# One fused Perceiver block: the attention step reordered on four engines

## The chip, the core and the metric

The kernel runs on one core of a Trainium2 chip. The metric is the device time of one execution in microseconds. Three runs of the kernel before took 1516.54, 1517.63 and 1518.15 us; the median is 1517.63 us. The execution that the profiler recorded took 1515.36 us, of which the trace spans 1513.6 us from the first to the last instruction. A core has five engines that run their own instruction lists and wait for each other by semaphores: TensorE (PE in the profile; its weight loads are PEld), VectorE (DVE), ScalarE (ACT), GpSimd (POOL) and SyncE (SP, which only issues DMAs here).

## The reference

The input is x with 32 batches of 32 tokens and 512 features, and a context of 32 batches with 257 rows of 384 features. Three residual parts follow one another:

```
x = x + cross_attention(layernorm(x), ctx)         # 16 heads, softmax over the 257 context rows
x = x + ssm(layernorm(x))                          # state-space scan over the 32 tokens of a batch
x = x + moe(layernorm(x))                          # top 2 of 8 experts, plus one shared expert
# ssm: delta = softplus(x @ Wd + bd);  B = x @ Wb + bb;  C = x @ Wc + bc;  A = -exp(A_log)
#      h = exp(delta * A) * h + (delta * x) * B ;  y = sum_n(h * C) + x * D_skip
```

## The kernel before, in words

A prologue normalises x and computes all queries. Then the function `each_slot` (L374 to L386) runs 40 steps, named (g, r) with r from 0 to 3. Step (g, r) serves batch b = 4g + r of the attention; four batches make one tile of 128 tokens. The groups g = 0 to 2 and 7 to 9 are written out, g = 3 to 6 are a loop on the chip. Attention runs in g = 0 to 7. The state-space part of a tile starts one group after its attention and goes on in the next, so that a step of g = 2 to 7 carries one batch of attention, and one quarter (128 of 512 features, called a block) of the state-space scan of an earlier tile. In g = 8 and 9 only state-space blocks and half of the shared expert are left. After that the experts' matmuls run, which load all expert weights.

Each engine has one `step` function, and the order in which a step's calls stand there is the order of its queue; no engine overtakes within its queue. What matters for the change:

- PE, in a step: transposes of the next batch's context (L1282), keys (L1296), at r = 2 the product for B and C (L1377), transposes of the previous batch's probabilities (L1326, L1332), values (L1304), at r = 2 the delta product (L1395), at r = 3 the transposes of the state-space output (L1349), scores in four blocks (L1314) and the previous batch's outputs (L1342, L1343). Scores use two banks in turn, S0 and S1, so the third and fourth block wait until ScalarE has taken the exponentials of the first and second.
- DVE: statistics of a later context batch (L718), additions over the 16 states (`state_add`, L778) and the output y (L812), the drive product delta*x*B (L818), context normalisation (L676), the maxima of the four score blocks (L836), the scan (L825), the division by the softmax sums (L858, L861), the product with C (L867). At r = 1 and r = 3 a residual sum with its normalisation is added (L842 or L872 to L676), at r = 2 the softplus chain (L854, L882 to L890).
- ACT: key copies (L1075), context copies (L1058), 16 decay exponentials (L1112), probability copies (L1066, L1068), value copies (L1082), the softmax exponentials (L1148), head copies (L1089), and at r = 2 the softplus functions Abs, Exp (L1152, L1154), Ln and Exp (L1168, L1171). A switch between functions of different tables inserts a table load.
- POOL: reciprocal square roots (L579), the query layout of the next batch (L596), one small product for the last context row (L618), and at r = 2 the DMA that spreads B and C over all partitions (L640) and the product du = delta*x (L645).

Softplus is computed as max(z, 0) + ln(1 + e) - (1 + e - 1 - e)/(1 + e) with e = exp(-|z|), so its chain passes twice between DVE and ACT.

## Time and profile before

| what | value |
|---|---|
| median of three runs | 1517.63 us |
| the profiled execution | 1515.36 us, span 1513.6 us |
| PE busy | 1267.8 us (84%) |
| DVE busy | 958.1 us (63%) |
| ACT busy | 741.0 us (49%) |
| POOL busy | 205.1 us (14%) |
| attention, groups of four steps in the loop | about 95.4 us each |
| chain that ended last | PE 62%, DVE 19%, issue 8%, ACT 5%, POOL 4% |

The shares are averages over parts with different limits: first steps with attention alone, then steps with state-space blocks, then state-space blocks alone, then 600 us of expert matmuls. So the profile is read by stage. A DVE that is busy 63% of the span is busy four fifths of the time in the loop.

### The profile page before, as it was taken

To read this page: it belongs to the slowest core of one execution; us is meant where nothing else is said; L and a number is where in the kernel's file an instruction comes from. 1 tells how busy PE (TensorE), PEld (TensorE's weight loads), DVE (VectorE), ACT (ScalarE), POOL (GpSimd) and SP (SyncE) were. 2 spreads that over 40 slices of the span, in tenths; PEclk is the share of its full clock that TensorE was granted. 3 is DMA by queue.
4 is the path that set the end of the run, shared out by engine and by line. 5 is a ranking of instruction groups with operands and counts; after the bars stand their busy time and mean duration, and the time that the engine had idled before them with its cause. 6 is when DMAs were issued, how large, how long until landed. Compare 5 with 4: busy or idle time off the path is not lost.

```text
span 1513.6 us, 19765 instructions
## 1 busy us (share of the span) xinstructions
PE 1267.8 (84%) x6502; PEld 963.1 (64%) x6503; DVE 958.1 (63%) x1395; ACT 741.0 (49%) x1741; POOL 205.1 (14%) x227
## 2 busy tenths in 40 slices
PE   2899988789787897878966568979999999999990
PEld 1466666566565666566644223429989998899980
DVE  7233358888787787888779893124546645476664
ACT  1244567566665666656754541013444544455550
POOL 5011112212222121221210003000000000000004
PEclk9999999999898998989986788999999999999995
DMA  5000020200202002020013103222546646367655
GB/s 206 21 21 22 22 77 11 78 22 12 77 10 77 21 11 76 10 77 11 1 56 116 56 0 118 97 84 84 161 147 206 185 145 186 122 205 230 187 158 184
DMA packets 134121, 135.90 MB, mean 90 GB/s; under 512 B 6530, under 2 KB 108212, under 8 KB 132916
## 3 DMA queue, kind: packets, MB, share of 16 engines
q1 hardware_dynamic: 129300, 106.21, 22.6%
q0 software_dynamic: 4768, 29.00, 5.2%
q8 instruction: 31, 0.51, 0.1%
q14 instruction: 22, 0.18, 0.0%
HBM read 122.47 MB, written 12.71 MB: 89 GB/s over the span
## 4 chain that ended last, share of the span: by engine, by line
PE 62%; DVE 19%; issue 8%; ACT 5%; POOL 4%; DMA 1%; DVEq 0%; POOLq 0%; ACTq 0%; SPq 0%
PE T L1474 10%; PE K L1474 9%; PE K L1296 7%; PE S L1482 7%; DVE work L825 7%; PE K L1304 6%; PE S L1314 3%; DVE work L778 2%; DVE work L867 2%; PE T L1360 2%; PE Y L1482 2%; PE K L1250 2%; PE K L1360 2%; DVE work L818 2%; PE R L1395 2%
## 5 line engine op out<-in xcount | busy, mean ns | idle before, releaser
L1296 PE MATMUL K<-work 128*128 128x257 f32 x768 | 191.0, 406 | 49.8 <-ACT work L1075 49.7
L978 DVE TENSOR_TENSOR w_part<-ffn,w_part 128x1536 fp32r<-128x1536 f32 x91 | 159.6, 1755 | 91.2 <-ACT w_part L1202 90.7
L1296 PEld LDWEIGHTS K<-work 128*128 128x128 f32 x768 | 151.4, 204 | 78.8 <-ACT work L1075 56.4
L1304 PE MATMUL K<-work 128*128 128x512 f32 x384 | 170.1, 592 | 0.0
L1474 PE MATMUL T<-xgT,w_part 128*128 128x256 f32 (+1 forms) x1056 | 157.4, 299 | 10.2 <-issue 6.8
L1474 PEld LDWEIGHTS T<-xgT,w_part 128*128 128x128 f32 x1056 | 150.0, 191 | 20.7 <-issue 12.4
L1112 ACT ACTIVATE work<-work 128x124 f32<-128x124 f32 x512 | 151.1, 385 | 12.3 <-DVE work L825 10.1
L1474 PE MATMUL K<-xgT,w_part 128*128 128x256 f32 (+1 forms) x1056 | 155.3, 296 | 0.0
L836 DVE TENSOR_REDUCE work<-S 128x1 f32<-128x257 f32 x128 | 53.6, 423 | 150.0 <-PE S L1314 149.0
L1202 ACT CAST w_part<-ffn 128x1536 fp32r<-128x1536 f32 x91 | 133.9, 1476 | 27.0 <-PE Y L1482 26.8
L1474 PEld LDWEIGHTS K<-xgT,w_part 128*128 128x128 f32 x1056 | 146.1, 190 | 0.0
L825 DVE TENSOR_TENSOR_SCAN work<-work 128x2048 f32<-128x2048 f32 x32 | 141.3, 4417 | 1.0 <-DVE work L818 0.5
L1482 PE MATMUL S<-w_part,hT 128*128 128x512 f32 x528 | 136.2, 394 | 0.0
L1304 PEld LDWEIGHTS K<-work 128*128 128x128 f32 x384 | 70.5, 190 | 76.9 <-issue 76.5
L1314 PE MATMUL S<-work 128*128 128x257 f32 x256 | 73.6, 412 | 49.3 <-ACT work L1148 49.3
L1219 ACT ACTIVATE shared<-T 128x320 f32<-128x320 f32 x88 | 38.5, 437 | 149.9 <-PE K L1474 149.9
L618 POOL TENSOR_TENSOR work<-work 128x128 f32<-128x128 f32 x32 | 51.2, 1601 | 404.3 <-DVE work L861 300.7
L1482 PEld LDWEIGHTS S<-w_part,hT 128*128 128x128 f32 x528 | 94.8, 188 | 16.3
L1148 ACT ACTIVATE work<-S,work 128x257 f32<-128x257 f32 x128 | 59.6, 470 | 83.4 <-DVE work L836 83.3
L1075 ACT ACTIVATE work<-K,par 128x257 f32<-128x257 f32 x128 | 61.2, 479 | 74.7 <-PE K L1296 74.0
L778 DVE TENSOR_TENSOR work<-work 128x1024 f32<-128x1024 f32 (+3 forms) x128 | 87.8, 686 | 4.2 <-DVE work L718 0.8
L669 POOL DMA_INDIRECT shared<-slot_outs,ffn x16 | 17.6, 1098 | 537.1 <-DMA slot_outs<-y_out 532.5
(207 smaller groups left out, 1933.2 us busy)
## 6 DMA issues: line engine op xcount, KB each, us to landing
ffn<-in_L_ffn_Wg SPq DMA_DIRECT2D x91, 256.0 KB, 2.9
ffn<-in_L_ffn_Wu SPq DMA_DIRECT2D x91, 256.0 KB, 3.2
ffn<-in_L_ffn_Wd SPq DMA_DIRECT2D x91, 256.0 KB, 3.7
work<-bc_scratch POOLq DMA_DIRECT2D x8, 2048.0 KB, 7.5
work<-in_ctx SPq DMA_DIRECT2D x32, 384.0 KB, 3.1
ffn<-slot_rows SPq DMA_DIRECT2D x9, 768.0 KB, 4.9
slot_outs<-y_out SPq DMA_DIRECT2D x8, 512.0 KB, 3.5
x_sb<-in_x SPq DMA_DIRECT2D x2, 1024.0 KB, 7.8
```

The costliest lines, as they stand in the source:

```text
L778: dve.tensor_tensor(dst, drive[:, 0:half, :], drive[:, half:2 * half, :], ALU.add).then_inc(sum_ready, 1)
L825: dve.tensor_tensor_scan(state.rearrange("p n t -> p (n t)"), decay.rearrange("p n t -> p (n t)"), drive.rearrange("p n t -> p (n t)"), 0. ...
L978: dve.tensor_tensor(w_part[:, c % WS, 1, :, :], w_raw[:, c % WS, :, :], w_part[:, c % WS, 0, :, :], ALU.subtract).then_inc(w_low, 1)
L1075: act.activation(kT[:, p, m, :], KV[m % 2][:, 0:N], ACT.Identity, bias=col["k_b"][:, m:m + 1]).then_inc(k_evac, 1)
L1112: act.activation(later(decay[:, n, :]), later(dt[:, m, :]), ACT.Exp, scale=A_sb[:, m, n:n + 1]).then_inc(decay_ready, 1)
L1202: act.copy(w_part[:, c % WS, 0, :, :], w_raw[:, c % WS, :, :]).then_inc(w_high, 1)
L1296: ins = mm(KV[m % 2][:, 0:N], k_w_sb[:, c, m * P:(m + 1) * P], ctxT[:, p, c, 0:N], start=(c == 0), stop=(c == CB - 1))
L1304: ins = mm(KV[n % 2][:, :], ctxT[:, p, c, n * P:(n + 1) * P], v_w_sb[:, c, :], start=(c == 0), stop=(c == CB - 1))
L1314: mm(SC[m % 2][:, 0:N], q_diag[:, p, m, :, :].rearrange("p h t -> p (h t)"), kT[:, p, m, :], start=True, stop=True).then_inc(s_done, 1)
L1360: ins = mm(dst[n % 2][0:rows, :], w[:, k, at:at + rows], qT[:, k, cols], start=(k == 0), stop=(k == DB - 1))
L1474: ins = mm(dst[c % 2][:, 0:width], w_part[:, c % WS, a, i, k * P:(k + 1) * P], xgT[:, b, k, 0:width], start=(k == 0 and a + b == 0), stop= ...
L1482: ins = mm(DBK[t][0:rows, :], hT[:, c % 3, a, at:at + rows], w_part[:, c % WS, b, 2, :], start=(c == 0 and a + b == 0), stop=(c == NI - 1 ...
```

## The change

Five things move; what is computed stays the same.

- PE: the first two score blocks stand right behind the keys, the other two behind the transposes of the previous probabilities; values come after them. On DVE the maxima come in two pairs, on ACT the exponentials in two pairs, with the probability copies between them. The decay exponentials on ACT now stand behind the exponentials.
- Softplus: at r = 2 the chain goes to the end of `one_plus`; Ln, Exp and the rest run in r = 3, between the two pairs of exponentials (ACT) and of maxima (DVE). The product du moves from POOL to DVE. At r = 3 the drive product stands behind the residual sum.
- The product with C (`read_block`) moves from the end of a step to the start of the next.
- B and C are spread by two DMAs of half the size, C at r = 3 and B at r = 2, with semaphores of their own.
- ACT's tables are loaded by explicit instructions: one set that has Exp and Ln is loaded at the start and stays, another for Silu is loaded around the shared expert's blocks.

In the following order listings a row is a line of the kernel, the operation and output<-input by the program's names; S, K, T, Y and R are PSUM banks, `work` is the SBUF area of the attention stage. Line numbers are those of each kernel's own file.

PE in one attention step before: keys (K, 257 wide), probability transposes (T, Y), values (K, 512 wide), then all four score blocks (S):

```order
L1282 MATMUL T<-ident,work 128x128 x6
L1296 MATMUL K<-work 128x257 x12
L1326 MATMUL T<-ident,work 128x128 x8
L1332 MATMUL Y<-ident,work 32x128 x4
L1304 MATMUL K<-work 128x512 x6
L1314 MATMUL S<-work 128x257 x4
```

And PE in the same step now:

```order
L1350 MATMUL T<-ident,work 128x128 x6
L1364 MATMUL K<-work 128x257 x12
L1382 MATMUL S<-work 128x257 x2
L1394 MATMUL T<-ident,work 128x128 x8
L1400 MATMUL Y<-ident,work 32x128 x4
L1382 MATMUL S<-work 128x257 x2
L1372 MATMUL K<-work 128x512 x6
```

The scores stand in two pairs ahead of the values, with the probability transposes between the pairs.

ACT before, from the exponentials of a step r = 2 (L1148) through softplus with its two table loads to the decay exponentials of step r = 3 (L1112):

```order
L1148 ACTIVATE work<-S,work 128x257 x4
L1152 ACTIVATE work<-work 128x512
L1154 ACTIVATE work<-work 128x512
L1089 COPY featT<-Y 32x4x32 x4
L1168 ACT_TABLE_LOAD
L1168 ACTIVATE work<-work 128x512
L1171 ACT_TABLE_LOAD
L1171 ACTIVATE work<-work 128x512
L1075 ACTIVATE work<-K,par 128x257
L1058 ACTIVATE work<-T,par 128x256 x3
L1075 ACTIVATE work<-K,par 128x257 x3
L1112 ACTIVATE work<-work 128x4x31 x16
```

And ACT now, from the end of r = 2 to the decay exponentials of r = 3 (L1162); L1167 are the exponentials, L1116 and L1118 the probability copies, L1179 and L1182 Ln and Exp of softplus:

```order
L1174 ACTIVATE work<-work 128x512
L1139 COPY featT<-Y 32x4x32 x4
L1125 ACTIVATE work<-K,par 128x257
L1108 ACTIVATE work<-T,par 128x256 x3
L1125 ACTIVATE work<-K,par 128x257 x3
L1167 ACTIVATE work<-S,work 128x257 x2
L1116 COPY work<-T 128x512 x2
L1118 COPY work<-Y 32x512
L1179 ACTIVATE work<-work 128x512
L1182 ACTIVATE work<-work 128x512
L1167 ACTIVATE work<-S,work 128x257 x2
L1162 ACTIVATE work<-work 128x4x31 x16
```

Ln and Exp no longer stand ahead of the key copies (L1125) of r = 3, but behind them; both table loads are gone, and the decay exponentials went from ahead of the probability copies to behind all four exponentials.

DVE before, from the scan of a step r = 2 to the statistics and first addition of r = 3:

```order
L825 SCALAR_TENSOR_TENSOR work<-work 128x2048
L854 TENSOR_TENSOR work<-R,par 128x512
L858 RECIPROCAL work<-work 128x4
L861 TENSOR_SCALAR work<-work 128x257 x4
L867 TENSOR_TENSOR work<-work 128x2048
L882 TENSOR_SCALAR work<-work 128x512
L884 SCALAR_TENSOR_TENSOR work<-work 128x512
L887 TENSOR_TENSOR work<-work 128x512
L888 SCALAR_TENSOR_TENSOR work<-work 128x512
L890 TENSOR_TENSOR work<-work 128x512
L718 BN_STATS work<-work 128x6 x2
L778 TENSOR_TENSOR work<-work 128x1024
```

DVE now, in r = 3: the first pair of maxima (L814), the end of softplus with du (L864 to L869), the second pair, the residual sum (L841 to L776), and the division (L819, L822):

```order
L814 TENSOR_REDUCE work<-S 128x1 x2
L864 TENSOR_TENSOR work<-work 128x512
L865 SCALAR_TENSOR_TENSOR work<-work 128x512
L867 TENSOR_TENSOR work<-work 128x512
L869 TENSOR_TENSOR work<-work,qT 128x512
L814 TENSOR_REDUCE work<-S 128x1 x2
L841 TENSOR_TENSOR x_sb<-x_sb,R 128x512
L771 BN_STATS work<-x_sb 128x6
L774 BN_AGGR work<-work 128x2
L776 TENSOR_SCALAR work<-work 128x1
L819 RECIPROCAL work<-work 128x4
L822 TENSOR_SCALAR work<-work 128x257 x4
```

The last three operations of softplus went from the end of r = 2 into the middle of r = 3, where they stand ahead of the second pair of maxima.

The diff, cut to its core. Lines with a plus are new or moved; the lines that they replace are the `step` functions shown above.

```diff
+def spread(at, loaded):
+    pool.dma_start(BC[:, at:at + NS, :].rearrange("p n t -> p (n t)"),
+                   bc_dram[at:at + NS, :].rearrange("n t -> (n t)").unsqueeze(0).to_broadcast([P, NS * P])
+                   ).then_inc(loaded, 16)
...
+    if r == 3 and one:
+        at_least(pool, read_ready, (g - 1) * DB)
+    if attend:
         if not is_int(b, B - 1):
             query_diag(b + 1, 1 - r % 2)
             last_column(b + 1, 1 - r % 2)
+    if r == 3 and one:
+        spread(NS, C_loaded)
...
+    if r == 3 and two:
+        rstd(brstd[:, 1, :], bvar[:, 1, :], 1, P, bvar_ready[1], brstd_ready[1], g - 1)
     if r == 2 and one:
...
+        at_least(pool, drive_ready, (g - 1) * DB)
         pool.wait_ge(bc_stored, g * 16)
     if attend:
         last_row(b, r % 2)
...
     if r == 2 and one:
...
+        spread(0, B_loaded)
...
+def read_block(h, m):
+    dve.wait_ge(state_ready, h * DB + m + 1)
+    dve.wait_ge(C_loaded, (h + 1) * 16)
+    dve.tensor_tensor(drive, state, BC[:, NS:, :], ALU.mult).then_inc(read_ready, 1)
...
+def one_plus(h):
+    dve.wait_ge(pexp_done, h + 1)
+    dve.tensor_scalar_add(dt_one, dt_exp, 1.0).then_inc(one_ready, 1)
+    dve.wait_ge(one_ready, h + 1)
+    dve.scalar_tensor_tensor(dt_exp, dt_one, 1.0, dt_exp, ALU.subtract, ALU.subtract).then_inc(dt_chain, 1)
+def softplus(h):
+    dve.wait_ge(dt_chain, h * 3 + 1)
+    dve.wait_ge(inv_exp, h + 1)
+    dve.tensor_tensor(dt_exp, dt_exp, dt_one, ALU.mult).then_inc(dt_chain, 1)
+    dve.scalar_tensor_tensor(dt, dt_pre, 0.0, dt, ALU.max, ALU.add).then_inc(dt_chain, 1)
+    dve.wait_ge(dt_chain, h * 3 + 3)
+    dve.tensor_tensor(dt, dt, dt_exp, ALU.subtract).then_inc(dt_ready, 1)
+    dve.wait_ge(dt_ready, h + 1)
+    dve.tensor_tensor(du, dt, qT[:, :, bass.ds(h * P, P)], ALU.mult).then_inc(du_ready, 1)
...
+    before = last_block(g, r, one, two)
+    now = ssm_block(g, r, one, two)
     if ahead:
         context_stats(b + 2, g * 2 + (r // 2 + 1), p)
...
     if before:
         h, m = before
         n = h * DB + m + 1
...
+        read_block(h, m)
+    if before:
         if m == 0:
             at_least(dve, ssm_done, h)
...
+        for i in range(SUM_STEPS):
+            if i == 0:
+                dve.wait_ge(read_ready, n)
+                if ahead:
+                    dve.wait_ge(cs_done, (b + 3) * NT)
+            else:
+                dve.wait_ge(sum_ready, (n - 1) * SUM_STEPS + i)
             state_add(n, i)
+            if i == 0 and ahead:
+                context_moments(b + 2, p)
+            if i == 1 and ahead:
+                context_var(b + 2, p)
...
+    elif ahead:
+        dve.wait_ge(cs_done, (b + 3) * NT)
+        context_moments(b + 2, p)
+        context_var(b + 2, p)
+    if attend:
+        maxima(b, p, (0, 1))
+    if r == 3 and one:
+        softplus(g - 1)
+    if attend:
+        maxima(b, p, (2, 3))
+    if now and r != 3:
+        drive_block(*now)
+    if r == 1 and one:
+        first_sum(g - 1)
+    if r == 3 and two:
+        second_sum(g - 2)
+    if attend:
+        softmax_scale(b, p)
+    if r == 1 and one:
+        first_norm(g - 1)
+    if r == 3 and two:
+        second_norm(g - 2)
+    if now and r == 3:
         drive_block(*now)
     if ahead:
         context_normalise(b + 2, p)
...
+    if r == 2 and one:
+        pre_softplus(g - 1)
     if now:
         scan_block(*now)
     if r == 2 and one:
...
+        one_plus(g - 1)
...
+def table(no):
+    act.add_instruction(mybir.InstLoadActFuncSet(name=nc.get_next_instruction_name(),
+                                                 engine=mybir.EngineType.Activation, act_func_set_id=no))
...
+def exponentials(b, p, blocks):
+    for m in blocks:
+        act.wait_ge(max_ready, b * DB + m + 1)
+        act.activation(prob[:, p, m, :], SC[m % 2][:, 0:N], ACT.Exp, bias=neg_max[:, p, m:m + 1],
+                       accum_out=prob_sum[:, p, m:m + 1]).then_inc(exp_done, 1)
+def second_softplus(h):
+    at_least(act, du_ready, h)
+    act.wait_ge(one_ready, h + 1)
+    act.activation(dt, dt_one, ACT.Ln).then_inc(ln_done, 1)
+    act.wait_ge(ln_done, h + 1)
+    act.wait_ge(dt_chain, h * 3 + 1)
+    act.activation(dt_one, dt, ACT.Exp, scale=-1.0).then_inc(inv_exp, 1)
...
+    if attend:
+        at_least(act, pT_done[NT], b - 1)
+        at_least(act, lp_ready, b - 1)
+        exponentials(b, p, (0, 1))
+        if not is_int(b, 0):
+            prob_out(b - 1, 1 - p)
+    if r == 3 and one:
+        second_softplus(g - 1)
+    if attend:
+        exponentials(b, p, (2, 3))
+    elif is_int(b, B):
+        prob_out(B - 1, (B - 1) % 2)
     if now:
         decay_exp(*now)
     if attend:
...
         for n in range(NT):
             value_out(b, p, n)
...
     if r == 2 and one:
...
+        first_softplus(g - 1)
     if attend:
         if not is_int(b, 0):
             heads_out(b - 1)
     elif is_int(b, B):
...
         heads_out(B - 1)
...
+    blocks = due_blocks(g, r)
+    if blocks:
+        table(SILU_SET)
+    for c in blocks:
         shared_silu(c)
+    if blocks:
+        table(EXP_LN_SET)
...
+def scores(b, p, blocks):
     pe.wait_ge(qd_ready, b + 1)
...
+    for m in blocks:
...
     if attend:
+        scores(b, p, (0, 1))
         if not is_int(b, 0):
             prob_transpose(b - 1, 1 - p)
...
+        scores(b, p, (2, 3))
+    elif is_int(b, B):
+        prob_transpose(B - 1, 1)
...
+    if attend:
+        values(b, p)
     if r == 3 and two:
         pe.wait_ge(ssm_ready, (g - 1) * DB)
         at_least(pe, pre_ready, g if one else TT)
         turn(lambda m: yT[:, m, :], ssm_done)
     if attend:
...
         if not is_int(b, 0):
             outputs(b - 1, 1 - p)
     elif is_int(b, B):
...
         outputs(B - 1, 1)
```

## Rows read from the trace of the kernel before

**Rows 1.** Stretches: busy us (instructions) of each engine, PE clock granted, DMA share, GB/s
```profile
424.00:520.00 96.00, 79.08 (x400) 59.66 (x400) 77.26 (x114) 60.93 (x174) 20.28 (x20) 0.93 0.11 38
788.00:910.00 122.00, 69.96 (x213) 37.97 (x213) 109.40 (x100) 57.08 (x152) 7.07 (x7) 0.75 0.14 53
```
**Rows 2.** Chain of waits: start us, us, engine, tile, line, count
```profile
84.78 1.13 PE S L1314 x4
...
236.84 1.13 PE S L1314 x4
...
330.09 2.07 PE S L1314 x4
...
369.50 3.57 PE R L1395 x32
...
403.52 1.14 PE S L1314 x4
...
711.73 1.89 PE S L1314 x4
...
797.90 1.23 DVE work L778
```
**Rows 3.** Timeline, ACT and PE: start us, us, instruction, [idle before <-releaser]
```profile
385.18 1.28 ACT L1168 ACT_TABLE_LOAD   x1 [1.57 <-DVE work L882]
...
389.69 5.21 PE L1296 MATMUL K<-work 128*128 128x257 f32 x12 [7.82 <-ACT work L1075]
...
425.45 2.05 PE L1314 MATMUL S<-work 128*128 128x257 f32 x4 [4.49 <-ACT work L1148]
```
**Rows 4.** Timeline of DVE, from a step r = 3 into r = 0
```profile
402.27 0.86 DVE L836 TENSOR_REDUCE work<-S 128x1 f32<-128x257 f32 x2 [2.77 <-PE S L1314]
404.23 0.88 DVE L836 TENSOR_REDUCE work<-S 128x1 f32<-128x257 f32 x2 [1.10 <-PE S L1314]
405.03 4.41 DVE L825 TENSOR_TENSOR_SCAN work<-work 128x2048 f32<-128x2048 f32 x1
...
410.60 2.29 DVE L867 TENSOR_TENSOR work<-work 128x2048 f32<-128x2048 f32 x1
412.81 0.68 DVE L872 TENSOR_TENSOR x_sb<-x_sb,R 128x512 f32 x1
...
415.43 0.55 DVE L676 TENSOR_SCALAR work<-x_sb,work 128x512 f32 x1 [0.67 <-POOL work L579]
416.01 1.02 DVE L718 BATCH_NORM_STATS2 work<-work 128x6 f32<-128x384 f32 x2
...
421.24 2.28 DVE L818 TENSOR_TENSOR work<-work 128x2048 f32<-128x2048 f32 x1
```
**Rows 5.** Timeline of ACT in the same two steps
```profile
402.81 0.48 ACT L1148 ACTIVATE work<-S,work 128x257 f32<-128x257 f32 x1 [0.42 <-DVE work L836]
...
413.60 4.72 ACT L1112 ACTIVATE work<-work 128x124 f32<-128x124 f32 x16
418.22 1.05 ACT L1066 COPY work<-T 128x512 f32<-128x512 f32 x2
```
**Rows 6.** Timeline of PE in the same stretch
```profile
407.82 5.37 PE L1296 MATMUL K<-work 128*128 128x257 f32 x24
...
414.34 5.32 PE L1304 MATMUL K<-work 128*128 128x512 f32 x12
```
**Rows 7.** Timeline of ACT in the prologue
```profile
24.78 1.28 ACT L1048 ACT_TABLE_LOAD   x1 [24.78 <-PE T L1241]
```
**Rows 8.** Timeline of DVE behind the attention
```profile
842.60 0.69 DVE L887 TENSOR_TENSOR work<-work 128x512 f32<-128x512 f32 x1 [3.32 <-ACT work L1171]
...
848.08 0.35 DVE L812 SCALAR_TENSOR_TENSOR work<-qT,par,work 128x128 f32<-128x128 f32 x1
```
**Rows 9.** DVE groups by shape, 356 to 452 us: count, busy us, mean ns, idle before
```profile
L812 DVE SCALAR_TENSOR_TENSOR work<-qT,par,work 128x128 f32<-128x128 f32 x4 | 3.6, 907 | 0.6 <-DVE work L778 0.5
```

**Rows 10.** The page's DMA issues: tile, queue, count, KB each, us to landing
```profile
work<-bc_scratch POOLq DMA_DIRECT2D x8, 2048.0 KB, 7.5
```

More of the change, by code:

```diff
@@ L786, in tile_of, with drive_block, scan_block @@
                 return v[:, bass.ds(g, 1), :].rearrange("p a d -> p (a d)")
+            def drive_block(h, m):
+                dve.wait_ge(du_ready, h + 1)
+                dve.wait_ge(B_loaded, (h + 1) * 16)
+                dve.tensor_tensor(drive, BC[:, 0:NS, :], du[:, m, :].unsqueeze(1).to_broadcast([P, NS, P]),
+                                  ALU.mult).then_inc(drive_ready, 1)
+            def scan_block(h, m):
+                dve.wait_ge(decay_ready, (h * DB + m + 1) * NS)
+                dve.wait_ge(drive_ready, h * DB + m + 1)
+                dve.tensor_tensor_scan(state.rearrange("p n t -> p (n t)"), decay.rearrange("p n t -> p (n t)"),
+                                       drive.rearrange("p n t -> p (n t)"), 0.0, ALU.mult, ALU.add).then_inc(state_ready, 1)
@@ new lines, in softmax_scale, with first_sum @@
+            def softmax_scale(b, p):
+                dve.wait_ge(exp_done, (b + 1) * DB)
+                dve.reciprocal(prob_inv[:, p, :], prob_sum[:, p, :]).then_inc(inv_ready, 1)
+                dve.wait_ge(inv_ready, b + 1)
+                for m in range(DB):
+                    dve.tensor_scalar(prob[:, p, m, :], prob[:, p, m, :], prob_inv[:, p, m:m + 1], None,
+                                      ALU.mult).then_inc(prob_ready, 1)
+            def first_sum(h):
+                dve.wait_ge(yt_done, h + 1)
+                dve.tensor_tensor(tile_of(x_sb, h), tile_of(x_sb, h), R0[:, :], ALU.add).then_inc(x1_ready, 1)
+                dve.wait_ge(const_ready, 2)
+                dve.wait_ge(x1_ready, h + 1)
+                tile_stats(0, h)
@@ L791, in step @@
                 ahead = attend and not (isinstance(b, int) and b >= B - 2)
+                before = last_block(g, r, one, two)
+                now = ssm_block(g, r, one, two)
                 if ahead:
                     context_stats(b + 2, g * 2 + (r // 2 + 1), p)
-                    dve.wait_ge(cs_done, (b + 3) * NT)
-                before = last_block(g, r, one, two)
                 if before:
@@ L863, in step @@
-                if now:
-                    h, m = now
-                    dve.wait_ge(state_ready, h * DB + m + 1)
-                    dve.tensor_tensor(drive, state, BC[:, NS:, :], ALU.mult).then_inc(read_ready, 1)
-                if r == 3 and two:
-                    h = g - 2
-                    dve.wait_ge(ssm_done, h + 1)
-                    dve.tensor_tensor(tile_of(x_sb, h), tile_of(x_sb, h), R0[:, :], ALU.add).then_inc(x2_ready, 1)
-                    dve.wait_ge(const_ready, 2)
-                    dve.wait_ge(x2_ready, h + 1)
-                    tile_stats(1, h)
-                    dve.wait_ge(brstd_ready[1], h + 1)
-                    normalise(n_tok, tile_of(x_sb, h), bmv[:, 1, 0:1], brstd[:, 1, :], w_ready)
@@ L1306, in values @@
                     ins.then_inc(v_done, 1)
-            def scores(b, p):
+            def scores(b, p, blocks):
                 pe.wait_ge(qd_ready, b + 1)
-                for m in range(DB):
+                for m in blocks:
                     pe.wait_ge(k_evac, b * DB + m + 1)
@@ L1402, in step @@
                 if attend:
-                    scores(b, p)
                     if not is_int(b, 0):
@@ L1406, in step @@
                 elif is_int(b, B):
-                    prob_transpose(B - 1, 1)
                     outputs(B - 1, 1)
```

124 lines of the change are left out of this document (34 added, 90 removed).

## The prediction

> **What bounds the kernel now.** I read first the busy times by stretch, then the chain of waits, then the timelines of the engines in one turn of the loop. In a loop turn of 96 us DVE is busy 77.3 us and PE 79.1 us, and ACT 60.9 us; the granted clock is 0.93 [rows 1]. No engine is full, so the order of waits decides. The chain shows the period: the second score pair of a batch marks a step, and from 330.09 to 425.45 us, one group, 95.4 us pass [rows 2]; from 330.09 to 711.73 are four groups, again 95.4 each. PE works without a gap from that pair to the end of the values: 403.52 [rows 2] to 414.34 + 5.32 = 419.66 [rows 6], 16.1 us, or 17.0 with the first pair. Four steps of PE with the extra products of r = 1 and r = 2 are some 75 us, so PE idles about 20 us per group, in two kinds of places. At r = 2 it waited 7.82 us for a key copy, since ACT had a table load and the softplus functions ahead of it; the 12 key matmuls behind took 5.21 us [rows 3], as long as 24 take elsewhere [rows 6], so they ran at the lower of the clock's two levels (1.2 GHz). And before the third score block it waited 4.49 us for an exponential [rows 3], because DVE came to the maxima late.
>
> DVE's own list per step [rows 4]: scan 4.4; statistics, additions and output 5.0 (416.01 to 421.24, less a short wait); drive 2.2; product with C 2.3; the four maxima 1.7; division 1.2 (end of the scan, 409.44, to 410.60); context normalisation about 0.8 (two of 384, scaled from the 0.55 of one of 512). That is 17.6; r = 1 and r = 3 add a residual sum of 1.95 (412.81 to 415.43, less its wait of 0.67) and 0.55, r = 2 and r = 3 share softplus. Some 80 us per group: DVE is the engine nearest its limit, and what the change can win is DVE's and PE's idle time.
>
> **The new period, step by step.** I put 0 at DVE's first maximum. The second pair of maxima starts 1.96 us later (402.27 to 404.23) and is done at 2.8; this handover over ACT and PE stays. From the scan to the next step's first maximum DVE now does scan, statistics, C product and additions: 4.4 + 2.3 + 5.0 = 11.7 us in every step.
>
> ACT starts the first exponential at 0.54 (402.81) [rows 5] and has two at about 1.55; then come the three probability copies, 1.05 for two and half of that for the third, until 3.2; the second pair until 4.25; then the decay exponentials, 4.72 [rows 5], until 9.0. The scan can start at 9.1. Before, the decays stood ahead of the exponentials and never held the scan here, so this is a new wait.
>
> - r = 0: DVE alone would be at the scan at 2.8 + 2.2 + 1.2 + 0.8 = 7.0; it waits for the decays until 9.1. 9.1 + 11.7 = 20.8.
> - r = 1: with the residual sum and its normalisation 2.8 + 2.2 + 1.95 + 1.2 + 0.55 + 0.8 = 9.5, no wait for decays. 21.2.
> - r = 2: the softplus sum hides in the wait; 9.1, then the two operations of `one_plus`, 1.1. 21.9. PE's delta product (3.57 [rows 2]) ends near 5.9, before DVE needs it at 7.0. Both table loads (1.28 each [rows 3]) and the wait of 7.82 are gone.
> - r = 3: DVE waits behind the first pair for ACT: exponentials and copies until 3.2, Ln and Exp of 512 elements at about 0.6 each, handover: 4.6. Queued behind this wait are the second maxima, so also the second exponentials and the decays. Softplus with du, four operations of 0.69 [rows 8], until 7.35; second pair 8.2; residual sum 10.15; division 11.35; normalisation 11.9; drive 14.1; context 14.9. The decays are done at about 13.7. 14.9 + 11.7 = 26.6. PE gets the next context only at 14.9; with transposes, keys and first score (0.7 + 5.2 + 0.5) it is ready at 21.3, so it does not hold DVE.
>
> Sum 90.5. PE's score pairs behind an idle time can run at the lower level: 2.05 against 1.13 us, so I add 0.9 for one pair per group: 91.4 against 95.4, 4.0 us less. In r = 0 to 2 PE reaches the first score 2 to 3.6 us before DVE, so PE is off the path by that.
>
> Costs that I put at nothing: du on DVE is in the sum (0.69), and POOL's list gets shorter. C's DMA goes out early in r = 3 and is first read a step later, 20 us; B's is read about 25 us after its issue. The undivided DMA landed in 7.5 us [rows 10], so both stay hidden; a late one would cost its lateness once per group.
>
> **The ledger**, by the second score pair. Prologue: the first table load of 1.28 [rows 7], which held the transposes that feed the queries, goes; and the pair of batch 0 stands ahead of the values, 5 us: 84.78 [rows 2] becomes 78.5. In groups 0 and 1 there is little state-space work and PE is the bound; with scores split, no wait for exponentials is left: one step of 13.9 (17.0 without a previous batch's outputs and transposes, 4.0 of rows 2 and 6, plus 0.9 of waiting for the exponential), four of 17.0, 19.1 and 20.6 for r = 1 (three small products more) and r = 2 (delta) of group 1, and 25.5 for its r = 3 (the walk above without the residual sum). Together 147.1, so batch 8 moves from 236.84 to 225.6: 11.2 us gained, of which 5 are the pair's new place; in the later steps DVE's maxima, and not the values, are on the path, so they stay won. Group 2: 93.3 to 91.4, 13.1 in all. Four loop groups: 16.0 more, 29.1 at 711.73. From there to the first addition of (8, 0) at 797.90 were 86.2 us; now -1.25 + 20.8 + 21.2 + 20.0 + 20.8 + 0.5 = 82.1 (the last two steps have no context to prepare): 33.2. Behind the attention, DVE has 109.4 of 122 us [rows 1] and keeps its list; what goes there is the softplus wait of 3.32 us [rows 8], now covered by the C product and additions: 36.5. The experts' stretch has the same code and shifts as a whole. 1515.4 - 36.5 = 1478.9; the median lies 2.3 above the profiled execution, so 1481 us. The unshown handovers can be 0.5 us off per step either way, 12 us over 24 full steps: 1470 to 1493.
>
> **Rivals.**
> *PE loses its clock (slower).* Place: PE in r = 0 to 2. Now nearly every step has an idle time of 1.5 to 4 us ahead of the third score block and one near 4.5 at r = 3, instead of one of 7.8. For it: 4.49 and 7.82 us were followed by the lower level, and behind the attention, with PE busy 70 of 122 us, the mean clock is 0.75 [rows 1]. Against it: PE's share in the loop does not fall. The three steps need 17.4, 18.5 and 21.6 us of PE at full rate; at a mean of 0.78 that is 22.3, 23.7 and 27.7, and PE, not DVE, sets them: with r = 3 100.3 per group, 4.9 more than before, 29 over six groups, less the 14.5 won outside them: 1532. It decides from a mean of about 0.80 down, where the result is slower.
> The Trainium skill, TensorE: Matmul & The Clock Gate, What's actually happening, says that the lower level is the default and that activity releases the higher one. By that rule many short idle times could be worse than one long one; the trace agrees as to 7.82 and 4.49 us and shows nothing of many short ones.
>
> *New waits on ACT eat the loop's gain.* The decays stand last in a queue of exponentials and copies, and r = 3 strings maxima, softplus and maxima over three engines. For it: DVE already waits 2 us in r = 0 and 2 and 3.7 in r = 3 in my walk. If each step takes 1.0 us more, the groups win nothing (95.4): 36.5 - 24 = 12.5 us, 1505.
>
> *DVE gets shorter.* The output y took 907 ns in the loop [rows 9] and 0.35 us behind the attention [rows 8], where POOL has no query layout to write. POOL's layout waits for a variance that now stands behind the second addition instead of the first, so y could fall ahead of it, with the maxima, which read PSUM, beside it: 4 x 0.55 = 2.2 us per group, 13 over six: 1468.
> The Trainium skill, GPSIMD Engine Reference, Specifications, says that GpSimd shares its SBUF interfaces with VectorE and that they collide where a VectorE instruction has two SBUF inputs. The two durations agree; by the rule y is short if POOL comes later.
>
> **How the numbers follow.** Forecast 0.62; shorter DVE 0.13; waits on ACT 0.15; clock 0.06; something unforeseen that leaves no change 0.04. A difference under 0.2% (3 us) can't be told from none. The forecast, the shorter DVE and most of the third are faster: 0.88; within 0.2% 0.04; slower, with a part of the third, 0.08. The range goes from 1462 to 1506, and leaves out the clock case and the ends of the others.
>
> **What would show it.** Right: groups of 90 to 92 us in the loop; in r = 3 an idle time of 3 to 4 us on DVE ended by ACT's Exp; the scan of r = 0 and 2 held about 2 us by decays; no table load between 60 and 800 us; PE's wait at the keys of r = 3 gone. Wrong: PE, and not DVE, on the chain ahead of the first score pair; a granted clock under 0.85 in the loop; DVE waiting for a B or C DMA; groups over 94 us.

## The result, and the profile after

The changed kernel takes 1457.03 us (median of four runs, 1455.71 to 1461.11). The kernel before, run beside it on the same chip, took 1517.09 us (1515.61 to 1518.15). The ratio is 0.9609, with a 95% interval from 0.9588 to 0.9631. So it is 60 us faster, where 36.5 were forecast, and the time lies 5 us below the range. The profiled execution took 1455.71 us, its span is 1453.9 us.

| the prediction's ledger, second score pair of a batch | before | forecast | after |
|---|---|---|---|
| batch 0 | 84.78 | 78.5 | 78.45 |
| batch 8 | 236.84 | 225.6 | 222.56 |
| batch 12 | 330.09 | 317.0 | 308.03 |
| batch 28 | 711.73 | 682.6 | 663.28 |
| first addition of (8, 0) on DVE | 797.90 | 764.7 | 741.66 |

The markers of after, from the timelines of PE and DVE (start, duration, engine, line, operation, in brackets the idle time before and what ended it):

```profile
78.45 1.13 PE L1382 MATMUL S<-work 128*128 128x257 f32 x4 [0.77 <-ACT work L1167]
222.56 1.98 PE L1382 MATMUL S<-work 128*128 128x257 f32 x4 [3.63 <-ACT work L1167]
308.03 1.13 PE L1382 MATMUL S<-work 128*128 128x257 f32 x4 [1.21 <-ACT work L1167]
663.28 1.13 PE L1382 MATMUL S<-work 128*128 128x257 f32 x4 [1.26 <-ACT work L1167]
...
741.66 2.74 DVE L784 TENSOR_TENSOR work<-work 128x1024 f32<-128x1024 f32 x4
```

The prologue came out as forecast. Everything that was missed lies between 80 and 742 us: 3.0 us by batch 8, 5.9 more in group 2, 10.3 more in the four loop groups (88.8 us each on average, where 91.4 were forecast and 95.4 had been), 3.7 behind them. After that 3.5 us more are gained, where 3.3 were forecast.

By stretch (length, then busy us and instructions of PE, PEld, DVE, ACT and POOL, granted clock, DMA share, GB/s), a turn of the loop and the stretch behind the attention, against [rows 1]:

```profile
398.00:486.00 88.00, 77.27 (x401) 58.84 (x402) 76.04 (x113) 58.09 (x173) 12.83 (x20) 0.96 0.12 42
728.00:852.00 124.00, 73.30 (x235) 38.37 (x234) 112.90 (x103) 62.07 (x173) 6.94 (x11) 0.77 0.14 52
```

The work is nearly the same as before (DVE 76.0 against 77.3 us, PE 77.3 against 79.1), but it fits into 88 us instead of 96. DVE is now busy 86% of a turn instead of 80%, and the clock is granted at 0.96 instead of 0.93. The chain of waits shows the same shift: PE's share falls from 62% to 54%, and DVE's rises from 19% to 26%.

```profile
PE 54%; DVE 26%; issue 10%; ACT 7%; POOL 2%; DMA 1%; DVEq 0%; POOLq 0%; ACTq 0%; SPq 0%
```

The table of waits (engine, tile and line that waits, what it waits for, us in total, times, longest) shows the largest change in one row. First before, then after:

```profile
DVE work L836 <- PE S L1314: 149.0, 62, 13.2
```

```profile
DVE work L814 <- PE S L1382: 94.8, 36, 9.8
```

DVE waited 149.0 us for scores before its maxima, and now waits 94.8, some 70 of it in the first eight batches, where PE is the bound. These 54.2 us are not the whole account. DVE's waits for POOL's reciprocal square roots fell from 16.4 to 2.0 us and its busy time from 958.1 to 947.1, and new waits came in: 13.3 us for the decays ahead of the scan and 6.3 for the first Exp of softplus. The wait that the prediction named at r = 2, PE's 7.82 us for a key copy [rows 3], is gone.

The walk by steps can be read on DVE. This is its timeline in after from r = 3 to r = 1 (maxima L814, scan L803, additions L784, output y L899, end of softplus L864, residual sum L841):

```profile
369.64 1.27 DVE L899 SCALAR_TENSOR_TENSOR work<-qT,par,work 128x128 f32<-128x128 f32 x1 [0.16 <-DVE work L784]
370.84 0.74 DVE L814 TENSOR_REDUCE work<-S 128x1 f32<-128x257 f32 x2
375.18 0.69 DVE L864 TENSOR_TENSOR work<-work 128x512 f32<-128x512 f32 x1 [3.59 <-ACT work L1182]
...
378.94 0.69 DVE L841 TENSOR_TENSOR x_sb<-x_sb,R 128x512 f32 x1 [0.23 <-PE R L1417]
...
385.81 4.41 DVE L803 TENSOR_TENSOR_SCAN work<-work 128x2048 f32<-128x2048 f32 x1
...
396.42 0.35 DVE L899 SCALAR_TENSOR_TENSOR work<-qT,par,work 128x128 f32<-128x128 f32 x1
396.69 0.75 DVE L814 TENSOR_REDUCE work<-S 128x1 f32<-128x257 f32 x2
398.65 0.88 DVE L814 TENSOR_REDUCE work<-S 128x1 f32<-128x257 f32 x2 [1.21 <-PE S L1382]
...
405.22 4.42 DVE L803 TENSOR_TENSOR_SCAN work<-work 128x2048 f32<-128x2048 f32 x1 [1.36 <-ACT work L1162]
...
412.88 1.23 DVE L784 TENSOR_TENSOR work<-work 128x1024 f32<-128x1024 f32 x1
...
415.77 1.25 DVE L899 SCALAR_TENSOR_TENSOR work<-qT,par,work 128x128 f32<-128x128 f32 x1
416.95 0.74 DVE L814 TENSOR_REDUCE work<-S 128x1 f32<-128x257 f32 x2
```

In r = 3 the scan starts 14.97 us after the first maximum (370.84 to 385.81); 14.9 were forecast, and the wait for ACT's Exp is 3.59 us, as the walk had it. The residual sum behind it waits 0.23 us for PE's transposes, which the walk does not name. In r = 0 the scan starts at 8.53 (396.69 to 405.22), not at 9.1. And from a scan to the next first maximum 10.88 us pass where y takes 0.35 us, and 11.73 where it takes 1.25; the prediction had 11.7 everywhere.

### The profile page after: what moved, and what is told of

It reads as the page before. It is cut to its first block, busy times and chain, and to the rows that moved or that the text cites. A ratio compares the mean times of both kernels' runs of the same rounds, so it can differ in the third digit from the quotient of the medians.

```text
span 1453.9 us, 19772 instructions
## 1 busy us (share of the span) xinstructions
PE 1254.9 (86%) x6502; PEld 958.9 (66%) x6503; DVE 947.1 (65%) x1403; ACT 719.1 (49%) x1726; POOL 162.7 (11%) x227
## 3 DMA queue, kind: packets, MB, share of 16 engines
q1 hardware_dynamic: 129300, 106.21, 23.4%
## 4 chain that ended last, share of the span: by engine, by line
PE 54%; DVE 26%; issue 10%; ACT 7%; POOL 2%; DMA 1%; DVEq 0%; POOLq 0%; ACTq 0%; SPq 0%
PE T L1544 10%; PE K L1544 10%; PE S L1552 8%; DVE work L803 6%; PE K L1372 5%; DVE work L809 5%; PE K L1364 4%; DVE work L784 4%; ACT work L1162 3%; DVE work L797 2%; PE S L1382 2%; PE Y L1552 2%; PE K L1318 2%; PE S L1529 2%; ACT work L1167 2%
## 5 line engine op out<-in xcount | busy, mean ns | idle before, releaser
L1364 PE MATMUL K<-work 128*128 128x257 f32 x768 | 181.0, 393 | 0.0
L1162 ACT ACTIVATE work<-work 128x124 f32<-128x124 f32 x512 | 151.0, 385 | 26.7 <-DVE work L803 20.1
L803 DVE TENSOR_TENSOR_SCAN work<-work 128x2048 f32<-128x2048 f32 x32 | 141.4, 4420 | 14.0 <-ACT work L1162 13.3
L814 DVE TENSOR_REDUCE work<-S 128x1 f32<-128x257 f32 x128 | 51.4, 420 | 95.5 <-PE S L1382 94.8
L1552 PEld LDWEIGHTS S<-w_part,hT 128*128 128x128 f32 x528 | 94.8, 188 | 16.3
L1125 ACT ACTIVATE work<-K,par 128x257 f32<-128x257 f32 x128 | 61.3, 479 | 78.8 <-PE K L1364 78.3
L1167 ACT ACTIVATE work<-S,work 128x257 f32<-128x257 f32 x128 | 59.3, 467 | 80.5 <-DVE work L814 80.5
L580 POOL TENSOR_TENSOR work<-work,neghalf 128x2 f32<-128x2 f32 (+2 forms) x49 | 36.7, 749 | 476.2 <-DVE work L733 272.9
L784 DVE TENSOR_TENSOR work<-work 128x1024 f32<-128x1024 f32 (+3 forms) x128 | 83.7, 654 | 5.0 <-DVE work L809 0.9
L1059 DVE TENSOR_TENSOR h_full<-shared,K 128x320 f32<-128x320 f32 x88 | 42.7, 485 | 63.1 <-ACT shared L1287 62.8
```

The source lines that it names most:

```text
L784: dve.tensor_tensor(dst, drive[:, 0:half, :], drive[:, half:2 * half, :], ALU.add).then_inc(sum_ready, 1)
L803: dve.tensor_tensor_scan(state.rearrange("p n t -> p (n t)"), decay.rearrange("p n t -> p (n t)"), drive.rearrange("p n t -> p (n t)"), 0. ...
L1162: act.activation(later(decay[:, n, :]), later(dt[:, m, :]), ACT.Exp, scale=A_sb[:, m, n:n + 1]).then_inc(decay_ready, 1)
L1167: act.activation(prob[:, p, m, :], SC[m % 2][:, 0:N], ACT.Exp, bias=neg_max[:, p, m:m + 1], accum_out=prob_sum[:, p, m:m + 1]).then_inc(ex ...
L1364: ins = mm(KV[m % 2][:, 0:N], k_w_sb[:, c, m * P:(m + 1) * P], ctxT[:, p, c, 0:N], start=(c == 0), stop=(c == CB - 1))
L1552: ins = mm(DBK[t][0:rows, :], hT[:, c % 3, a, at:at + rows], w_part[:, c % WS, b, 2, :], start=(c == 0 and a + b == 0), stop=(c == NI - 1 ...
```

## The experiments

All kernels were timed in three rounds against the kernel before (1516.85 to 1517.68 us). "Changed kernel" is the one predicted. It was timed again beside the experiments:

> The changed kernel once more, beside the next three on the same chip. Expected 1457 us, loop groups of 87.9 and 89.8 us in turn.

Measured: 1457.69 us, ratio 0.9619 [0.9602, 0.9635]. The time came as expected, the pattern did not: the loop groups took 88.6 to 89.0 us each. Differences below are taken from this value.

### Where y stands against POOL's query layout

POOL's layout product (L597) waits for a variance that DVE computes (`context_var`). It is moved ahead of or behind its place, which moves the layout against y:

```diff
 state_add(n, i)
-if i == 0 and ahead: context_moments(b + 2, p)
-if i == 1 and ahead: context_var(b + 2, p)
+if i == 0 and ahead: context_moments(b + 2, p); context_var(b + 2, p)
```

> The changed kernel with one DVE instruction moved: the context variance stands directly behind the first addition, as in the kernel before, so POOL may write its query layout earlier, against the output y. Theory (a part of the unforeseen gain is that y mostly starts ahead of POOL's layout): y takes 0.9 us or more in all steps with attention instead of in half of the loop's alone; 0.6 to 0.9 us more in some 15 steps, 9 to 13 us slower than the changed kernel, about 1468. Rival (the steps are set by ACT's decays or by PE, and y's length is hidden): under 3 us, 1457 to 1460.

Measured: 1467.19 us, ratio 0.9674 [0.9658, 0.9691], 9.5 us slower.

```diff
-if i == 1 and ahead: context_var(b + 2, p)
 ...
 dve.scalar_tensor_tensor(yT[:, m, :], ...)     # y
+if ahead: context_var(b + 2, p)
```

> The changed kernel with the context variance behind y. Theory: POOL's layout then always comes after y, y takes 0.35 us in all steps, so the 8 loop steps in which it took 1.25 us lose 0.9 each: 7 us less, about 1450. Rival (hidden anyway): 1456 to 1458.

Measured: 1446.36 us, ratio 0.9537 [0.9521, 0.9553], 11.3 us faster, where 7 were expected. POOL's timeline in after, beside the two rows of y shown above, then POOL and DVE with the variance last:

```profile
369.71 1.05 POOL L597 TENSOR_TENSOR work<-qT,work 128x512 f32<-128x512 f32 x1
...
396.48 1.21 POOL L597 TENSOR_TENSOR work<-qT,work 128x512 f32<-128x512 f32 x1
```

```profile
413.42 0.35 DVE L897 SCALAR_TENSOR_TENSOR work<-qT,par,work 128x128 f32<-128x128 f32 x1
...
414.59 1.07 POOL L597 TENSOR_TENSOR work<-qT,work 128x512 f32<-128x512 f32 x1
```

In the 16 steps of the loop in after, POOL starts 0.04 to 0.07 us behind y. At 369.64 y took 1.27 us and POOL 1.05; at 396.42 y took 0.35, and POOL 1.21 instead of 1.05. One of the two waits inside its own record; which one is read from the durations, since the starts lie the same way both times. In the six other steps with a layout POOL starts 0.15 to 0.20 us behind y, and y is always short. With the variance last POOL starts 1.17 to 1.21 us behind y, and y takes 0.35 in every step. With the variance first, POOL starts 0.25 to 0.42 us ahead, and y takes 0.91 to 1.03. Wherever y is long, in both kernels, it ends 0.15 us after POOL's layout. So the length of y is set by which of the two engines is first, and by how much. This is the rule of the Trainium skill, SBUF — State Buffer, section "SBUF: two separate sides": VectorE with two SBUF inputs and a GpSimd instruction that reads SBUF share a port pair that whoever starts first holds for its whole instruction. The trace agrees, with the numbers above.

In after 14 of the 24 steps between a scan and the next maxima have the short y and 10 the long one; in after_again it is 12 and 12, and 12 long ones at 0.9 us each are most of the 11.3 us. The eight times of the changed kernel lie within 5.4 us, the four with the variance last within 1.0. That fits an order that falls anew in each execution, but only two executions were traced.

The result with the variance first is a less clean test, and its match with the expected 9 to 13 us is in part luck. There the variance also stands ahead of the second addition, and from the first addition to y 3.00 to 3.16 us pass instead of 2.78 to 2.91: some 5 of the 9.5 us, summed over 22 steps, are not y's. From a scan to the next first maximum 11.5 to 11.7 us pass there (1.1 more behind r = 2, for `one_plus`), and in two steps DVE waits 1.64 us more for ACT's first Exp.

### Softplus one place earlier at r = 3, and the wait behind it

```diff
+if r == 3 and one: second_softplus(g - 1)
 exponentials(b, p, (0, 1))
 prob_out(b - 1, 1 - p)
-if r == 3 and one: second_softplus(g - 1)
```

> The changed kernel with softplus' Ln and Exp on ACT in r = 3 ahead of the first pair of exponentials instead of behind the probability copies. Theory (DVE is the path, and in r = 3 it waits 3.6 us for this Exp): the wait goes, r = 3 shrinks by 3.5 us in each of 7 groups, 24 us less, about 1433. Rival (the wait only moves: PE or the decays are late next in r = 3, or the next context): r = 3 shrinks by under 1.5 us, 1447 or more.

Measured: 1455.78 us, ratio 0.96 [0.9584, 0.9616]: 1.9 us, not 24, and the two intervals overlap. The theory fell. DVE's timeline shows that the wait only moved, from softplus to the residual sum (L841):

```profile
467.06 0.69 DVE L841 TENSOR_TENSOR x_sb<-x_sb,R 128x512 f32 x1 [3.93 <-PE R L1417]
```

The sum needs PE's transposes of the state-space output, and those stand behind the values in PE's queue. The row at 378.94 in after, 0.23 us for the same transposes, already showed that this wait was near. So another kernel moves these transposes ahead of the values as well:

```diff
 scores(b, p, (2, 3))
+if r == 3 and two: turn(yT, ssm_done)
 values(b, p)
-if r == 3 and two: turn(yT, ssm_done)
```

> The changed kernel with Ln and the second Exp ahead of the first exponentials at r = 3, and with PE's transposes of the state-space output ahead of the values; the variance stays behind the second addition. Theory: the two waits of r = 3 stand one behind the other (ACT's Exp at 3.6 us, then PE's transposes behind the values at 3.9), so only both moves together pay: about 3.5 us per group over six groups, 20 us: 1437 us, and what the variance behind y adds (11 us) stands beside it. Rival: r = 3 has a third wait behind these (decays or the next keys), and the gain beside the variance is under 8 us: 1449 to 1456 us.

Measured: 1434.32 us, ratio 0.9448 [0.943, 0.9466]: 23.4 us faster. Two waits stood one behind the other, and only both moves together pay. With the variance behind y as a third edit:

> The changed kernel with three moves: the context variance behind y, softplus' Ln and Exp ahead of the first exponentials in r = 3, and in r = 3 PE's transposes of the state-space output ahead of the values instead of behind them (the run before showed that DVE then waits for these). Theory: r = 3 shrinks by 3.9 us in 7 groups, 27 us, on top of the 11 of the variance: about 1419. Rival (the wait moves on again, to the decays or the next context): 1440 to 1446.

Measured: 1428.0 us (1426.62 to 1428.37), ratio 0.9407 [0.9391, 0.9423]. This version beats both kernels: some 90 us under the kernel before, 30 under the changed one, 9 short of what the theory had. On top of the two moves before, the variance gave 6.3 us and not the 11 that it gave alone. DVE's and PE's timeline of it, in r = 3 and in the r = 0 behind it:

```profile
448.63 1.55 DVE L864 TENSOR_TENSOR work<-work 128x512 f32<-128x512 f32 x1 [0.17 <-ACT work L1182]
...
452.93 0.68 DVE L841 TENSOR_TENSOR x_sb<-x_sb,R 128x512 f32 x1
...
470.62 0.75 DVE L814 TENSOR_REDUCE work<-S 128x1 f32<-128x257 f32 x2
473.10 0.42 DVE L814 TENSOR_REDUCE work<-S 128x1 f32<-128x257 f32 x1 [1.73 <-PE S L1382]
```

```profile
471.87 2.05 PE L1382 MATMUL S<-work 128*128 128x257 f32 x4 [3.73 <-ACT work L1167]
```

Both waits of r = 3 are gone (0.17 us, and none). What is left is in r = 0: PE is now 3.73 us early for the third score block, and the pair behind that idle time takes 2.05 instead of 1.13 us, the lower level of the clock. It is so in five of the groups.

### One part of the change undone

Scores: PE's order of before (probability transposes, values, then all four score blocks), the rest as changed.

```diff
-scores(b, p, (0, 1)); prob_transpose(b - 1, 1 - p); scores(b, p, (2, 3)); values(b, p)
+prob_transpose(b - 1, 1 - p); values(b, p); ...; scores(b, p, (0, 1, 2, 3))
```

> The changed kernel with PE's order of before: values behind the probability transposes, then all four score blocks, then the outputs; everything else as changed. Theory (the scores' place is needed for the rest, since ACT's value copies now stand behind the decays): PE may start the next keys only when the values are copied, about 9 us after the first maximum, and must then do keys, transposes, values and at r = 2 the small products before the next score; some 9 us more per group and 0.9 in each early step, 1505 to 1520, most of the gain gone. Rival (DVE alone sets the steps): up to 5 us slower, 1457 to 1462.

Measured: 1593.96 us, ratio 1.0504 [1.0487, 1.0522]: 136 us slower than the changed kernel, where some 50 to 60 were expected, and slower than the kernel before. The timelines of DVE and PE show why:

```profile
393.45 0.96 DVE L682 TENSOR_SCALAR work<-work 128x384 f32<-128x384 f32 x2
...
413.74 0.86 DVE L814 TENSOR_REDUCE work<-S 128x1 f32<-128x257 f32 x2 [7.61 <-PE S L1382]
```

```profile
394.46 1.54 PE L1350 MATMUL T<-ident,work 128*128 128x128 f32 x6 [0.21 <-DVE work L682]
...
413.10 1.03 PE L1382 MATMUL S<-work 128*128 128x257 f32 x4
```

In the kernel before, DVE normalised the next context ahead of the maxima of this batch. In the changed kernel it does so behind them. With scores last, the two engines therefore take turns: PE gets a context at 394.46 and has its scores only 18.6 us later, DVE waits, computes the maxima, and only then normalises the next context. A group takes 105.8 us, and DVE's waits for scores add up to 233.8 us instead of 94.8. The theory had PE wait for the value copies; PE waited 13.3 us for these in the whole run, and 67.1 for DVE's normalised context. So, as these timelines read, the new place of the scores is what the rest of the new order stands on; the normalisation was not moved by itself.

Decays: those of r = 0 to 2 back ahead of the softmax exponentials on ACT.

```diff
+if now and r != 3: decay_exp(*now)
 exponentials(b, p, (0, 1))
 ...
-if now: decay_exp(*now)
+if now and r == 3: decay_exp(*now)
```

> The changed kernel with the decay exponentials of r = 0 to 2 ahead of the softmax exponentials, where they stood before; r = 3 as changed. ACT is idle 2.4 to 2.9 us ahead of the first exponential there, the 16 decays take 4.7. Theory: the exponentials start 1.8, 2.35 and 2.15 us later in r = 0, 1 and 2; r = 0 gets back most of it, since the scan no longer waits 1.36 us for decays, r = 2 a part (0.76), r = 1 nothing; about 0.4 + 2.4 + 1.4 = 4.2 us per group, 25 over six, and up to 1 us more for each third and fourth score block that falls to the lower clock level behind a longer idle time: 1480 to 1500 us. Rival: the decays fit into ACT's idle time, and the scan's wait in r = 0 and r = 2 goes: 2.1 us per group less, 1444 us.

Measured: 1520.67 us, ratio 1.0028 [1.0015, 1.0041]: 63 us slower, the whole gain of the change, where 1480 to 1500 us were expected. ACT, PE and DVE at r = 1:

```profile
437.27 4.71 ACT L1162 ACTIVATE work<-work 128x124 f32<-128x124 f32 x16
441.88 0.46 ACT L1167 ACTIVATE work<-S,work 128x257 f32<-128x257 f32 x1
```

```profile
442.57 1.63 PE L1384 MATMUL S<-work 128*128 128x257 f32 x4 [4.71 <-ACT work L1167]
...
444.85 6.12 PE L1374 MATMUL K<-work 128*128 128x512 f32 x12
```

```profile
436.45 0.74 DVE L814 TENSOR_REDUCE work<-S 128x1 f32<-128x257 f32 x2
443.35 0.42 DVE L814 TENSOR_REDUCE work<-S 128x1 f32<-128x257 f32 x1 [6.15 <-PE S L1384]
```

The first exponential starts 5.4 us after the first maximum instead of 0.53. I had taken 2.35 us from the idle time of ACT in after. As I read the rows, the delay feeds itself: PE idles 4.71 us, its next matmuls run at the lower level (values 6.12 instead of 5.32), so the next keys and their copies on ACT come later too, and with them the decays. Groups of the loop take 97.7 to 99.1 us.

Softplus: the whole chain back in r = 2.

```diff
 if r == 2 and one: first_softplus(g - 1)          # ACT
+if r == 2 and one: second_softplus(g - 1)
 if r == 2 and one: one_plus(g - 1)                # DVE
+if r == 2 and one: softplus(g - 1)
```

> The changed kernel with the whole softplus chain back in r = 2 (Ln and the second Exp on ACT behind the first Exp, the last three DVE operations and du behind one_plus); all else changed. Theory: the split pays. At r = 2 DVE then waits about 1.4 us for Ln and Exp and does four operations of 0.69 more, 4.1 us per group later; at r = 3 the 3.6 us wait for ACT goes, but a part of it comes back as a wait of the residual sum for PE's transposes behind the values, as it did when Ln alone was moved ahead. So r = 3 gains next to nothing, and six groups cost 24 to 32 us: 1481 to 1489 us. Rival: the split only moves the work, since r = 3 gets shorter by as much as r = 2 gets longer: 1453 to 1460 us.

Measured: 1496.91 us, ratio 0.9881 [0.9853, 0.9909]: 39 us slower. The theory had direction and place right, and its size by 8 us too small. DVE at the end of r = 2 and in r = 3, and PE in r = 3:

```profile
464.88 0.69 DVE L864 TENSOR_TENSOR work<-work 128x512 f32<-128x512 f32 x1 [2.41 <-ACT work L1181]
...
485.85 0.69 DVE L841 TENSOR_TENSOR x_sb<-x_sb,R 128x512 f32 x1 [7.00 <-PE R L1416]
```

```profile
476.33 2.05 PE L1381 MATMUL S<-work 128*128 128x257 f32 x4 [5.52 <-ACT work L1166]
478.18 7.08 PE L1371 MATMUL K<-work 128*128 128x512 f32 x12
```

The wait of r = 3 does not go, it doubles: the residual sum waits 7.00 us for the transposes behind the values, which take 7.08 us behind an idle time of 5.52.

Product with C: back at the end of its own step.

```diff
-read_block(h, m)          # at the start of the next step
+read_block(*now)          # behind the scan
```

> The changed kernel with the product with C back at the end of its own step, ahead of the next step's statistics; all else changed. Theory: DVE does the same operations between the scan and the next maxima in either place, and nothing that it waits for changes, so the move was worth nothing: 1454 to 1461 us. Rival: the move pays, since the statistics stand between the scan and the product and cover a handover, or since the product frees the drive buffer or C later or earlier: over 1464 us, or under 1451 us where it cost something.

Measured: 1457.58 us, ratio 0.9617 [0.9601, 0.9633], the same as the changed kernel. This move was worth nothing, as the prediction's sum had it.

### The tables, from both sides

The explicit table loads are taken out of the changed kernel, and put into the kernel before:

```diff
-table(EXP_LN_SET) ... table(SILU_SET) ...
```

> The changed kernel without the explicit table loads, so that the automatic ones come back, two around Ln in each r = 3 and one that holds the first transposes. Theory: DVE's wait for softplus in r = 3 grows by two loads, 2.56 us, in 7 groups, plus 1.3 in the prologue: 19 us slower, about 1476. Rival (hidden behind the wait for other work): under 5 us, 1457 to 1462.

Measured: 1476.28 us, ratio 0.9729 [0.9713, 0.9745], 19 us slower than the changed kernel. ACT and DVE in r = 3:

```profile
380.43 1.28 ACT L1174 ACT_TABLE_LOAD   x1
381.73 0.63 ACT L1174 ACTIVATE work<-work 128x512 f32<-128x512 f32 x1
382.46 1.28 ACT L1177 ACT_TABLE_LOAD   x1
```

```profile
384.49 0.69 DVE L864 TENSOR_TENSOR work<-work 128x512 f32<-128x512 f32 x1 [6.29 <-ACT work L1177]
```

> The kernel before with the explicit table loads alone. Theory: at r = 2 the chain over ACT loses two loads, 2.56 us, in 8 groups, and the prologue 1.3: 22 us faster than before, about 1495. Rival (only ACT idles more): under 5 us, 1512 to 1517.

Measured: 1494.47 us, ratio 0.9847 [0.983, 0.9863], 23 us faster than the kernel before. PE's wait for the key copy at r = 2, 7.82 us in [rows 3], is now:

```profile
381.69 4.92 PE L1311 MATMUL K<-work 128*128 128x257 f32 x12 [5.26 <-ACT work L1083]
```

Two loads are gone, and the wait is 2.56 us shorter, twice 1.28. The two loads of r = 3 put back into the changed kernel lengthen DVE's wait by 2.70 (3.59 to 6.29). The Trainium skill, ScalarE: Activation LUTs, section "What ACT_TABLE_LOAD costs", states 1283 ns for a load and 1380 ns of draining beside it. The first agrees with the rows; of the second nothing is seen in this kernel, since the second load starts 0.10 us behind the function ahead of it and its own function follows 0.02 us after it, and the measured wait decides. So the tables alone are worth 19 to 23 us, about a third of the gain. The order without them gains 41 us (1517.68 to 1476.28).

## Why the prediction was right and wrong

**Right.** The direction, the prologue (78.45 against 78.5), DVE as the engine that sets the steps, the wait of r = 3 (3.59), no table load from 60 us to the end of the attention, the wait for keys at r = 2 gone, and a rest that only shifts. B and C stayed hidden (16 DMAs that land in 5.0 us), and the C product at no cost was tested by itself. The clock rival and the rival of new waits on ACT did not come: the granted clock rose, and no step but a few of r = 1 took longer than in the walk. The scan in r = 0 and 2 was held by the decays, but for 1.36 and 0.76 us where about 2 were forecast. The length of r = 3 came out (14.97 against 14.9) although the walk named one of two chains there: behind ACT's Exp stood PE's transposes, 3.93 us late once the Exp was early.

**Wrong: the size of three terms in the walk by steps.** Summed against the trace of after, up to batch 30:

| step of the prediction | forecast | measured | gain missed |
|---|---|---|---|
| scan to the next first maximum, 22 steps | 11.7 | 10.6 to 10.9 with y at 0.35; 11.7 to 11.8 with y at 1.25 | 10.8 us |
| scan of r = 0 and r = 2 behind the decays, 11 steps | 9.1 | 8.53 (once 8.94) | 5.9 us |
| score pair at the lower level, once in each of five groups | 0.9 | three pairs in all; r = 1 late by 2.2 in sum | 2.3 us |

The rest, some 4 us, lies in r = 3 of group 1, in the first steps, and in the last two.

- The first term. The prediction put y at 0.907 us [rows 9] into the forecast, and its being short into a rival at 0.13. It is short in 14 of 24 steps. The rival had the mechanism right, as the variance behind y shows (11.3 us faster with y short in every step). It had the condition right only outside the loop: in the loop the variance behind the second addition does not bring POOL behind y but level with it, within 0.07 us, and y is short in 6 of 16 steps. There a step with a short y is 0.82 us shorter than forecast. Of that 0.56 is y's own (0.27 us to the next start instead of 0.83), as the rival priced it. The rest, some 0.28, stood in no term: from the first addition to y 2.89 us pass instead of 3.17, now that the variance no longer stands ahead of the second addition. With a long y the step takes 11.73, and that it meets the 11.7 is luck: y takes 0.35 us more than assumed (1.18 to the next start), the additions 0.28 less.
- The second term was an error of reading. I added durations: two exponentials until 1.55, copies until 3.2, the second pair until 4.25. In the rows of ACT instructions overlap: in after the two exponentials start at 397.23, the copies at 398.14, the second pair at 399.56 and the decays at 400.47. That is 0.91, 1.42 and 0.91 us, and the decays start at 3.78. The rows of before could show it: the difference between two starts is the cost, not the duration. The Trainium skill, ScalarE: Activation LUTs, section "What ACT_TABLE_LOAD costs", has that too: ACTIVATE instructions back to back overlap by about 93 ns; the trace agrees, as one decay lasts 385 ns, and 512 of them keep ACT busy for 151.0 us, which is 295 ns each.
- The third term charged one slow pair per group. There were three in all (222.56, 328.30, 506.14), and none in after_again.

These rows of DVE in before, a first addition and the y behind it, belong to the first point, with 421.24 in [rows 4] as the next start and 412.88, 415.77 and 416.95 in after:

```profile
417.24 1.23 DVE L778 TENSOR_TENSOR work<-work 128x1024 f32<-128x1024 f32 x1 [0.21 <-DVE work L718]
...
420.41 0.90 DVE L812 SCALAR_TENSOR_TENSOR work<-qT,par,work 128x128 f32<-128x128 f32 x1 [0.16 <-DVE work L778]
```

These rows of ACT in after stand behind the second point, the decays last by the whole run's group (count, busy us, mean ns):

```profile
397.23 0.48 ACT L1167 ACTIVATE work<-S,work 128x257 f32<-128x257 f32 x1 [2.93 <-DVE work L814]
...
398.14 1.07 ACT L1116 COPY work<-T 128x512 f32<-128x512 f32 x2
399.08 0.57 ACT L1118 COPY work<-Y 32x512 f32<-32x512 f32 x1
399.56 0.46 ACT L1167 ACTIVATE work<-S,work 128x257 f32<-128x257 f32 x1
...
400.47 4.71 ACT L1162 ACTIVATE work<-work 128x124 f32<-128x124 f32 x16
```

```profile
L1162 ACT ACTIVATE work<-work 128x124 f32<-128x124 f32 x512 | 151.0, 385 | 26.7 <-DVE work L803 20.1
```

All three terms erred to the same side, so the range of 0.5 us per step, taken as if the errors could go either way, was too narrow downwards: the loop groups came out at 87.6 to 89.9 us, where 90 to 92 were to show it right.

Two smaller readings are off without touching the sum. PE was busy 79.1 of 96 us [rows 1], so it idled 17 us in a group and not 20. And the clock rival's 17.4, 18.5 and 21.6 us of PE in a step come from no row shown; the ledger itself has 17.0, 19.1 and 20.6.

The parts are not a sum. Undone one at a time, scores cost 136 us, decays 63, softplus 39, tables 19 and the C product nothing, together over four times the 60 us gained. Each new place pays only with the others there.

## What to carry to other kernels

Take the cost of queued instructions from the distance between their starts, and check whether the errors of a walk all lean one way. Where an engine waits in a step, look for the next wait behind it before moving anything: here a wait of 3.6 us in each group gave 1.9 us over the whole kernel, no more than the noise, when it was moved away, and over 20 when the one behind it went too. When an order is changed on several engines, a part that looks secondary (here, where the decays stand on ACT) can hold the whole gain.

## What was not expected of the hardware

- Which of two instructions on DVE and POOL is first, within 0.07 us, decides 0.9 us of DVE, and the outcome recurs: in every turn of the loop y is short behind the scan of r = 3 and long behind those of r = 0 and r = 2, in both traces of the changed kernel. Behind r = 1 it was long in two of four turns in after and in all four in after_again. What decides is open. Moving one small operation by one place settles it.
- The lower clock level behind a PE idle time spreads: behind 4.71 and 5.52 us the pair, and the 12 value matmuls too, took longer (6.12 and 7.08 us instead of 5.32). Behind 2.59 us the lower level came at 506.14 in the changed kernel (2.05 us for the pair) and did not at 418.19 (1.13).
